# Attention: the exponentials of two key tiles are added on GpSimd before the products with ones

### Which function is being tuned?

```python
h = _layernorm(x, axis=-1) * (1 + ca) + sa          # x: (2, 1024, 512)
attn = jnp.einsum('gqd,gkd->gqk', q, k) * norm      # g: 2 * 16 heads, d = 32
attn = jax.nn.softmax(attn, axis=-1)
ctx = jnp.einsum('gqk,gkd->gqd', attn, v)
...
x = x + ga * attention
x = x + gb * experts(_layernorm(x, axis=-1) * (1 + cb) + sb)
```

### What was edited?

The key tiles of a unit are taken in four pairs. GpSimd adds the exponentials of the two tiles of a pair, one head (128 x 1024) at a time, into a new buffer `acc`, of which there is one. TensorE multiplies `acc` by ones once for a pair, in key tiles 3, 5 and 7 and in key tile 1 of the next unit, behind the products with the values. An add waits until the sums of the pair before have been read from `acc`; the exponentials that overwrite a ring place wait for the add that read it. The last pair of the last unit is not added. The copy of the sums moves from key tile 0 to key tile 1 of the next unit and is apart from the copy of the context. On GpSimd `split_w` and `norm` stand between the adds.

```diff
--- before.py
+++ after.py
@@ -426,6 +426,13 @@
     MOVES = 12
     GROUPS = 2 * CC
 
+
+    SETS = [(0, 1), (2, 3), (4, 5), (6, 7)]
+    SUMS_AT = (3, 5, 7, 9)
+    ADDED = [kt for tiles in SETS for kt in tiles[1:]]
+    ADDS = len(ADDED)
+    NORM_AFTER = 6
+
     UNITS = [(hd, qt) for qt in range(QT) for hd in range(2)]
 
 
@@ -472,6 +479,7 @@
         part_h, part_l = part[:, 0], part[:, 1]
         w_raw = sb("w_raw", [P, KT, P])
         probs = sb("probs", [P, RING, 2, S])
+        acc = sb("acc", [P, 2, S])
         ones = sb("ones_col", [P, HN])
         mx = sb("mx", [P, 2, 2 * QT, CC])
         nmax = sb("nmax", [P, 2 * QT])
@@ -501,7 +509,10 @@
         s_st = sem("scores_t_ready")
         s_ex = sem("exp_done")
         s_pv = sem("pv_done")
+        s_add = [sem("exps_added0"), sem("exps_added1")]
+        s_on = sem("sums_done")
         s_oc = sem("context_copied")
+        s_os = sem("sums_copied")
         s_sd = sem("sums_stored")
         s_sr = sem("sums_spread")
         s_rs = sem("sums_inverted")
@@ -515,6 +526,12 @@
 
         def exps_done(u, kt, n):
             return TILES * u + 2 * CC * kt + n
+
+        def adds_to(u, kt):
+
+
+            tiles = next(tiles for tiles in SETS if kt in tiles)
+            return ADDS * u + ADDED.index(max(kt, tiles[1])) + 1
 
         def bank(what):
             return ps_s[use[what] % BANKS][:]
@@ -573,7 +590,7 @@
                                   wproj.rearrange("p k n -> p (k n)")).then_inc(s_wp, 16)
                 if u >= 1:
 
-                    eng.wait_ge(s_oc, u)
+                    eng.wait_ge(s_os, u)
                     ge(eng, s_sr, 16 * (u - 1))
                     eng.dma_start(sum_d, o_sb[0:P:HN, 1, :]).then_inc(s_sd, 16)
                 if u + 5 < PAIRS:
@@ -612,6 +629,19 @@
                 eng.tensor_tensor(wqk_l[:, u % 2], w_raw[:], wqk_h[:, u % 2].bitcast(F32), ALU.subtract)\
                     .then_inc(s_ws, 1)
 
+            def add(u, kt):
+                tiles = next(tiles for tiles in SETS if kt in tiles)
+                for hd in range(2):
+                    eng.wait_ge(s_ex, exps_done(u, kt, CC * (hd + 1)))
+                    new = probs[:, (QT * u + kt) % RING, hd, :]
+                    if kt == tiles[1]:
+                        ge(eng, s_on, len(SETS) * u + SETS.index(tiles))
+                        old = probs[:, (QT * u + tiles[0]) % RING, hd, :]
+                    else:
+                        eng.wait_ge(s_add[hd], ADDS * u + ADDED.index(kt))
+                        old = acc[:, hd, :]
+                    eng.tensor_tensor(acc[:, hd, :], old, new, ALU.add).then_inc(s_add[hd], 1)
+
             def norm(u):
                 eng.wait_ge(s_rb, 16 * GROUPS * (u + 1))
                 eng.wait_ge(s_oc, u + 1)
@@ -626,10 +656,13 @@
             split_w(2)
             split_w(3)
             for u in range(PAIRS):
-                if u + 4 < PAIRS:
-                    split_w(u + 4)
-                if u >= 1:
-                    norm(u - 1)
+                for kt in range(QT):
+                    if kt == 1 and u + 4 < PAIRS:
+                        split_w(u + 4)
+                    if kt in ADDED and not (u == PAIRS - 1 and kt in SETS[-1]):
+                        add(u, kt)
+                    if kt == NORM_AFTER and u >= 1:
+                        norm(u - 1)
 
         @block.tensor
         def _(eng):
@@ -686,12 +719,25 @@
                                     v_all[:, QT * (u // NI) + kt, head:head + HN],
                                     probs[:, (QT * u + kt) % RING, hd, cc * HALF:(cc + 1) * HALF],
                                     start=(kt == 0), stop=(kt == QT - 1))
-                for g in range(GROUPS):
-                    cc, hd = g // 2, g % 2
-                    mm = eng.matmul(ps_o[HN * g:HN * (g + 1), 1, :], ones[:],
-                                    probs[:, (QT * u + kt) % RING, hd, cc * HALF:(cc + 1) * HALF],
-                                    start=(kt == 0), stop=(kt == QT - 1))
                 mm.then_inc(s_pv, 1)
+
+            def sums(u, n):
+                final = n == len(SETS) - 1
+                if n == 0:
+                    ge(eng, s_os, u)
+                if u == PAIRS - 1 and final:
+                    sources = [probs[:, (QT * u + kt) % RING] for kt in SETS[n]]
+                else:
+                    for hd in range(2):
+                        eng.wait_ge(s_add[hd], adds_to(u, SETS[n][-1]))
+                    sources = [acc]
+                for k, src in enumerate(sources):
+                    for g in range(GROUPS):
+                        cc, hd = g // 2, g % 2
+                        mm = eng.matmul(ps_o[HN * g:HN * (g + 1), 1, :], ones[:],
+                                        src[:, hd, cc * HALF:(cc + 1) * HALF],
+                                        start=(n == 0), stop=(final and k == len(sources) - 1))
+                mm.then_inc(s_on, 1)
 
             for u in range(2):
                 for half in range(2):
@@ -720,11 +766,19 @@
                         weighted(u, kt - 1)
                     elif u >= 1:
                         weighted(u - 1, QT - 1)
+                    for n, step in enumerate(SUMS_AT):
+                        if step == kt:
+                            sums(u, n)
+                        elif step == kt + QT and u >= 1:
+                            sums(u - 1, n)
                     for w, m in post:
                         score(w, m)
                     if kt == ROW_AT and u + 1 < PAIRS:
                         max_rows(u + 1)
             weighted(PAIRS - 1, QT - 1)
+            for n, step in enumerate(SUMS_AT):
+                if step >= QT:
+                    sums(PAIRS - 1, n)
 
         @block.scalar
         def _(eng):
@@ -739,8 +793,12 @@
             def copy_context(u):
                 eng.wait_ge(s_pv, QT * (u + 1))
                 ge(eng, s_cn, u)
+                eng.activation(o_sb[:, 0], ps_o[:, 0], ACT.Copy).then_inc(s_oc, 1)
+
+            def copy_sums(u):
+                eng.wait_ge(s_on, len(SETS) * (u + 1))
                 ge(eng, s_sd, 16 * u)
-                eng.activation(o_sb[:], ps_o[:], ACT.Copy).then_inc(s_oc, 1)
+                eng.activation(o_sb[:, 1], ps_o[:, 1], ACT.Copy).then_inc(s_os, 1)
 
             for u in range(3):
                 for half in range(2):
@@ -752,12 +810,16 @@
                         eng.wait_ge(s_pv, old + 1)
                     for n in range(2 * CC):
                         hd, cc = n // CC, n % CC
+                        if old >= 0 and cc == 0:
+                            eng.wait_ge(s_add[hd], adds_to(old // QT, old % QT))
                         tile = 2 * CC * kt + n
                         eng.wait_ge(s_st, TILES * u + tile + 1)
                         eng.activation(probs[:, (QT * u + kt) % RING, hd, cc * HALF:(cc + 1) * HALF],
                                        ps_t[tile % BANKS][:], ACT.Exp, scale=SCALE).then_inc(s_ex, 1)
                     if kt == 0 and u >= 1:
                         copy_context(u - 1)
+                    if kt == SUMS_AT[-1] - QT and u >= 1:
+                        copy_sums(u - 1)
                     if kt in PROJ_AT and u + 3 < PAIRS:
                         high_part(u + 3, PROJ_AT.index(kt))
 
@@ -834,6 +896,7 @@
 
             u = PAIRS - 1
             eng.wait_ge(s_pv, QT * PAIRS)
+            eng.wait_ge(s_on, len(SETS) * PAIRS)
             eng.wait_ge(s_cn, PAIRS - 1)
             eng.wait_ge(s_cst, 16 * GROUPS * (PAIRS - 1))
             eng.reciprocal(rsum[:], ps_o[:, 1]).then_inc(s_rs, 1)
```

### What does the profiler show before the change?

The page is one execution under the profiler, slowest core; times in us unless marked ns, Lnnn a source line. Parts: engine busy times, 40 slices in busy tenths (PEclk is TensorE's granted clock), DMA queues, the critical chain, the costliest instruction groups (busy, mean ns, idle before and its releaser), DMA issues. The chain is left out here.

```text
span 1428.3 us, 18494 instructions
## 1 busy us (share of the span) xinstructions
PE 1317.6 (92%) x6640; PEld 793.6 (56%) x6640; DVE 751.6 (53%) x1365; ACT 519.3 (36%) x898; POOL 237.9 (17%) x217
## 2 busy tenths in 40 slices
PE   4989999999999999999958884999999999999996
PEld 2765545444545454454326663666666666667774
DVE  6528555565655565556137885322242324233898
ACT  2521444554544455455522222222222222222341
POOL 1131000000000000000003666000000000003774
PEclk8996999999999999999977885999999999999998
DMA  6523222222222222221126521976587648664851
GB/s 242 207 63 82 57 54 56 65 63 66 68 68 69 62 67 61 61 61 46 31 78 218 201 74 38 350 286 258 183 338 267 270 162 342 226 273 179 271 172 67
DMA packets 79810, 207.13 MB, mean 145 GB/s; under 512 B 22859, under 2 KB 31691, under 8 KB 74866
## 3 DMA queue, kind: packets, MB, share of 16 engines
q1 hardware_dynamic: 69106, 196.59, 41.3%
q0 software_dynamic: 10624, 9.50, 2.2%
HBM read 164.56 MB, written 41.16 MB: 144 GB/s over the span
## 5 line engine op out<-in xcount | busy, mean ns | idle before, releaser
L780 DVE TENSOR_REDUCE mx<-ps_s 128x1 f32<-128x512 f32 x512 | 317.3, 684 | 128.0 <-PE ps_s L656 127.9
L757 ACT ACTIVATE probs<-ps_t 128x512 f32<-128x512 f32 x512 | 268.0, 601 | 205.5 <-PE ps_t L674 205.0
L656 PE MATMUL ps_s<-stack 96*128 96x512 f32 x512 | 220.2, 452 | 5.2 <-issue 3.7
L674 PE MATMUL ps_t<-stack 98*128 98x512 f32 x512 | 206.4, 414 | 3.3 <-ACT probs L757 3.3
L656 PEld LDWEIGHTS ps_s<-stack 96*128 96x128 f32 x512 | 97.9, 196 | 102.4 <-DVE mx L780 62.4
L685 PE MATMUL ps_o<-probs,v_all 128*32 128x512 f32 x1024 | 136.3, 604 | 0.0
L1697 DVE TENSOR_TENSOR ws_l<-ws_raw,ws_h 128x1536 fp32r<-128x1536 f32 x44 | 77.2, 1757 | 111.8 <-ACT ws_h L1642 111.8
L674 PEld LDWEIGHTS ps_t<-stack 98*128 98x128 f32 x512 | 96.3, 190 | 70.0 <-issue 36.9
L691 PE MATMUL ps_o<-probs,ones_col 128*32 128x512 f32 x1024 | 133.3, 592 | 0.0
L1580 PE MATMUL ps_acc<-ws_h,wp_h 128*128 128x512 f32 x352 | 121.8, 407 | 4.0 <-DVE wp_h L1762 4.0
L619 POOL TENSOR_TENSOR cnorm<-o_sb,rsum 128x512 f32<-128x512 f32 x15 | 19.3, 1283 | 396.1 <-DMA rsum<-inv_d 396.1
(11 more groups left out here) (190 smaller groups left out, 1862.8 us busy)
## 6 DMA issues: line engine op xcount, KB each, us to landing
e_gu<-in_wgu SPq DMA_DIRECT2D x16, 2816.0 KB, 9.5
ws_raw<-in_wsh SPq DMA_DIRECT2D x44, 768.0 KB, 7.6
stack<-part SPq DMA_DIRECT2D x184, 128.0 KB, 2.4
e_da<-in_wd_a SPq DMA_DIRECT2D x16, 1024.0 KB, 5.6
e_db<-in_wd_b SPq DMA_DIRECT2D x16, 384.0 KB, 6.2
x_sb<-in_x SPq DMA_DIRECT2D x16, 256.0 KB, 4.6
wm<-in_wmod SPq DMA_DIRECT2D x4, 1024.0 KB, 6.8
xe_d<-zero SPq DMA_DIRECT2D x16, 256.0 KB, 8.6
```

The lines of the kernel that those rows point to most:

```text
L656: eng.matmul(bank(what), stack[0:STACK, u % SLOTS3, hd, qt * P:(qt + 1) * P], stack[0:STACK, u % SLOTS3, 2 + hd, cc * HALF:(cc + 1) * HALF ...
L674: eng.matmul(ps_t[tile % BANKS][:], stack[:, u % SLOTS3, 2 + hd, kt * P:(kt + 1) * P], stack[:, u % SLOTS3, hd, cc * HALF:(cc + 1) * HALF] ...
L757: eng.activation(probs[:, (QT * u + kt) % RING, hd, cc * HALF:(cc + 1) * HALF], ps_t[tile % BANKS][:], ACT.Exp, scale=SCALE).then_inc(s_ex, 1)
L780: eng.tensor_reduce(mx[:, u % 2, at, cc:cc + 1], bank(("S", u, m)), AX.X, ALU.max)\
```

### How long did it take before?

| | value |
|---|---|
| time, median of 3 runs | 1426.08 us (1425.87 to 1426.88) |
| the profiled execution: its time, its span | 1430.07 us, 1428.3 us |
| TensorE busy | 1317.6 us (92% of the span) |
| VectorE busy | 751.6 us (53%) |
| ScalarE busy | 519.3 us (36%) |
| GpSimd busy | 237.9 us (17%) |
| 160 to 640 us, within attention: TensorE busy in each 80 us | 79.86 us, granted clock 1.00 |
| the same stretches: VectorE, ScalarE, GpSimd busy in each 80 us | 45.91 to 47.60, 39.20 to 40.85, 2.57 to 7.37 us |

### What was expected?

TensorE was taken to bound the attention loop; 3.7 us a unit removed, less 0.4 for the ring and 0.5 for VectorE, left 2.8 us a unit, 45 us in all: 1381 us, between 1366 and 1400 us.

### Did it help?

The edit saved 3.5% of the run time.

The changed kernel takes 1375.33 us (median of 4 runs, 1372.41 to 1378.62) beside 1425.97 us before (4 runs, 1425.48 to 1426.88): 50.6 us less, a ratio of 0.9645, 95% interval 0.9622 to 0.9668.

The account below looks back on a forecast made before the run.

Parts of the forecast that it names:

- TensorE bounds the loop, and what leaves its queue is time: Attention loop: TensorE, busy throughout from 160 to 640 us at full clock, sets the end; other engines do not.
- A removed set is worth 0.93 us: TensorE's products with ones: four of eight sets removed per unit, 4 x 0.93 = 3.7 us of 38.05 us.
- The ring of sums and adds takes off 0.4 us a unit: One accumulator: sums, both adds and hand-overs take about 6.3 us per pair, costing 0.4 us a unit in places.
- The weight split (1.9 us): GpSimd's weight split, 1.9 us, was to run against the ring; part of the 0.4 us a unit taken off.
- The last unit runs against the ring: Last unit, without other work for TensorE, was to run against the ring; part of the 0.4 us a unit.
- VectorE in a shorter unit takes off 0.5 us: VectorE takes the same maxima in a shorter unit and already holds up score weight loads: 0.5 us a unit off.
- The chain of the sums through DMA has several us to spare: Sums through DMA start one key tile later, but the inverse stands in key tile 4, several us to spare.
- The sum: 2.8 us a unit, 45 us in all: Attention loop: gain left after taking 0.4 and 0.5 us off the 3.7 us a unit; 45 us in all.
- The slower way, an add of 4.6 us: Adds of 4.6 instead of 2.57 us: ring 10.4 us, unit 41.6 us, about 1483 us; chance of slower 0.04.

### Why was the prediction right, and which of its terms were not?

The main cause: the attention loop is bound by TensorE's queue, and the change takes four sets of products with ones per unit out of it, 0.86 us each (a set is the eight products that multiply the exponentials of a key tile, or a sum of two, by ones). A unit went from 37.9 to 34.5 us, and the whole loop from 587.0 to 533.0 us. That is 63 sets of 0.86 us, 54 us: 16 units of four, less one, as the last pair of the last unit is not added. This was shown by undoing each part alone. With all adds on GpSimd kept but the products with ones made for every key tile, the kernel took 0.9999 of the time before (0.9986 to 1.0013), and its loop 587.6 us. With the adds left out and the products still made once per pair, it took 1374.36 us beside 1375.46 us for the changed kernel in the same set of runs, and its loop 532.0 us beside 533.0. The products carry the gain and the adds cost about 1 us.

The forecast, 1381 us (45 us less), had this mechanism right. Its sum had a price and two allowances wrong, which in part cancelled.

- **TensorE bounds the loop, and what leaves its queue is time.** Right. It was busy 79.86 of 80 us at granted clock 1.00 before, and it is busy 439.18 of 440 us in the changed kernel.
- **A removed set is worth 0.93 us.** Slightly off: 0.86 us. The prediction used a mean of 0.88 us (products with the values) and 0.97 us (products with ones), the steps within a key tile. But the last products into `ps_o`, whichever they are, pay about 0.1 us more when full-width scores follow, and removing the ones moves that payment to the values, which take 1.00 us in place of 0.89. The right reading is from score to score: 1.86 us with both sets, 1.00 us with one. The trace of the kernel before has the same price at the end of its loop, where a set with ones is followed by one with values: 0.86 us. The Trainium skill, "TensorEngine Tiling (Array Packing)", section Key Properties, says that a change of the tiling mode drains TensorE, while different tiles of one mode work in parallel; the 0.89 us within the mode and the 1.00 us out of it agree with that rule, though no run here changed the mode alone: the weight load of a score, 0.19 us beside 0.11, could cost the step as well.
- **The ring of sums and adds takes off 0.4 us a unit.** With one accumulator, the next adds must wait for the sums, and the next sums for the adds; this ring was to hold TensorE up a little. This step failed. The ring's length was estimated well: adds of 2.387 us (2.57 had been estimated from twice the product of 128 x 512), so about 6.0 us a pair, where 6.3 had been expected. What was wrong is that it holds TensorE up: from 160 to 600 us no wait of TensorE for GpSimd is in the trace, and GpSimd waits 166.0 us for TensorE. In the full units TensorE comes to the sums every 6.7 to 10.6 us. The weight split (1.9 us), which was to run against the ring, stands between the adds of a unit's last pair and those of the next unit's first pair. The timeline of the changed kernel shows it to be done before TensorE starts the sums:

```profile
306.27 4.73 POOL L643 TENSOR_TENSOR acc<-probs 128x1024 f32<-128x1024 f32 x2 [3.16 <-PE ps_o L737]
...
310.95 0.61 POOL L627 CAST wqk_h<-w_raw 128x512 fp32r<-128x512 f32 x1
...
311.64 1.28 POOL L629 TENSOR_TENSOR wqk_l<-w_raw,wqk_h 128x512 fp32r<-128x512 f32 x1
...
314.33 4.72 POOL L643 TENSOR_TENSOR acc<-probs 128x1024 f32<-128x1024 f32 x2 [1.41 <-PE ps_o L737]
```

  The adds of the last pair end at 311.0 us, the split at 312.9, TensorE reaches the sums at 313.12, and GpSimd then waits 1.41 us for them. The two key tiles ahead have 11 plain score tiles, so GpSimd gets ahead there by more than the split takes.
- **The last unit runs against the ring.** It nearly does, but does not. With nothing but transposed scores beside the products, the changed kernel takes 6.26 us a pair, and without adds 6.22 us. The adds end 0.3 us before the sums start (650.43 and 650.77 us). TensorE's own pattern sets the pair: the fourth score tile waits for the first exponential of its key tile, as before the change. ScalarE does start its third exponential late there, right behind the add that frees the ring place, and TensorE has no need of it yet:

```profile
650.47 1.08 ACT L817 ACTIVATE probs<-ps_t 128x512 f32<-128x512 f32 x2 [0.57 <-POOL acc L643]
650.77 1.04 PE L737 MATMUL ps_o<-acc,ones_col 128*32 128x512 f32 x8
```

- **VectorE in a shorter unit takes off 0.5 us.** This step failed too: 0.0 us. VectorE is busy 284.21 of 440 us, and TensorE's loads wait for it 43.4 us over 12.8 units, beside 42.8 us over 12.7 before, 3.4 us a unit both times; a maximum still takes 683 ns. Four sets of 0.86 us make 3.44 us of the 3.45 us that the unit lost, so nothing is left for VectorE. Its busy share rose without a longer wait for it, and cost nothing here.
- **The chain of the sums through DMA has several us to spare.** Right. In the changed kernel the copy of the sums ends at 314.83 us, their reload is issued at 316.55 and lands within 3.9 us, and VectorE inverts them at 324.00, in its turn; it waits for this load in one of 15 units only, the last, where it has no other work for 13.4 us.
- **The sum: 2.8 us a unit, 45 us in all.** The measured unit lost 3.45 us. The price of a set was 0.3 us a unit too high and the two allowances 0.9 us too large, so the errors went against each other. The loop lost 54.0 us by the traces; the medians lost 50.6 us in the first runs and 53.9 us in the later ones. The forecast counted 64 sets, too, where 63 went. That 50.6 lies so near to the forecast 45 is in part luck: the medians are times of the whole kernel, and in six profiled executions the part behind the loop, which the change leaves alone, took 701.9 to 708.4 us. Which part of the kernel moved the first medians by less than the loop was not measured.
- **The slower way, an add of 4.6 us, which would give about 1483 us.** The condition did not come: 2.365 to 2.401 us over all 126 adds. The mechanism exists, and is costlier than was said: with each add made twice, 4.8 us a head, the kernel took 1565.51 us (one run) and the unit 45 us, 11.3 us a pair where 10.4 had been forecast for 4.6 us. The split adds to the ring, and TensorE, waiting, got a lower clock (0.87 to 0.96 in windows of 80 us). And the forecast took 38.05 us for every unit before, while the loop of the kernel before was 587.0 / 16 = 36.7 us a unit on average. The Trainium skill, "SBUF — State Buffer", section "SBUF: two separate sides", says that GpSimd shares a pair of ports with VectorE, locked against VectorE instructions that run in a two-port mode or have two inputs in SBUF. VectorE's maxima read PSUM, so by that rule no collision was due, and the unchanged 683 ns beside the adds agree.

### What carries over to other kernels?

When one engine's queue bounds a loop, cost a removal by the step from neighbour to neighbour with and without the group, not by the group's own step: what it costs to leave the group stays with whoever is last. Work moved to an idle engine cost next to nothing here (1 us of 533), as its ring (sums, two adds, hand-overs: about 6 us) was shorter than the bound engine's time for the same stretch (6.3 us at the tightest, 8.3 us on average), and with a ring of 11 us it set the time. The sign of it is whose wait grows: GpSimd waited for TensorE, never TensorE for GpSimd. An allowance for "the other engines are tighter now" should be read from a wait that the rows show to be exposed, or be left out.

### What did the runs show of the hardware that was not expected?

The adds of 128 x 1024 in fp32 were steady, 2.365 to 2.401 us, with VectorE, ScalarE, TensorE and the DMA queues all working beside them, and cost less than twice the product of 128 x 512 (1.285 us). In the run with doubled adds, waits of up to 2.7 us for the adds, with TensorE busy 64 to 72 of 80 us, came with a granted clock of 0.87 to 0.96 in the 80 us windows from 160 to 800 us, in place of 1.00. Behind 12 us with TensorE busy for 7.20, eight products with ones ran at a granted clock of 0.50 and took 1.87 us in place of 0.97, so the wait was followed by a slower set of products as well.

Eight products of 128 x 32 with 512 columns in fp32 took 0.86 us (with ones) or 0.88 us (with values) from start to start when another such set followed, and 0.97 or 1.00 us when full-width scores followed: 0.11 us more for both.
